# Attention and ternary FFN on eight cores: the order of ScalarE's work in the normalization, and when the first query weights and x are asked for

**Trace summary.** How to read it: one execution, slowest core, us unless ns; L and a number is a source line. 1 busy time by engine, 2 the same in 40 slices (tenths; PEclk the granted TensorE clock), 3 DMA queues, 4 the chain that set the end, 5 groups by cost and what they waited for, 6 DMA issues and landing times.

```text
span 2617.8 us, 39235 instructions; the slowest of 8 cores (2607.7 to 2617.8 us)
## 1 busy us (share of the span) xinstructions
PE 2546.4 (97%) x14368; PEld 1284.9 (49%) x14368; DVE 1284.6 (49%) x2114; ACT 1203.3 (46%) x1127; POOL 373.3 (14%) x451
## 2 busy tenths in 40 slices
PE   5979999999999999999999999999999999999998
PEld 2534455555555555555555444444444444444443
DVE  3355355655555555556666423667667660101011
ACT  4657344444444444557776401544545443323231
POOL 0000000000000000000000000554554551000000
PEclk9989999999999999999999999999999999999999
DMA  8553613223331325522432567656565568867581
GB/s 202 164 142 129 170 58 89 85 66 86 90 89 29 101 65 121 149 76 54 94 82 53 131 109 153 109 87 111 101 117 109 103 115 211 180 139 153 97 177 41
DMA packets 114379, 290.46 MB, mean 111 GB/s; under 512 B 10896, under 2 KB 52368, under 8 KB 109584
## 3 DMA queue, kind: packets, MB, share of 16 engines
q0 software_dynamic: 38000, 163.60, 34.0%
q1 hardware_dynamic: 72736, 99.18, 12.0%
q10 hardware_dynamic: 3456, 25.17, 3.0%
HBM read 358.68 MB, written 63.44 MB: 161 GB/s over the span
## 4 chain that ended last, share of the span: by engine, by line
PE 94%; DMA 2%; DVE 2%; issue 1%; ACT 1%; ACTq 0%; DVEq 0%
PE sc L537 13%; PE pa L391 12%; PE sc L613 10%; PE pa L387 9%; PE pa L481 5%; PE pa L496 5%; PE pav L418 5%; PE pa L537 5%; PE sc L411 5%; PE pav L461 4%; PE pa L613 4%; PE sc L391 3%; PE sc L387 3%; PE sc L515 3%; PE pav L537 3%; PE pav L613 2%
## 5 line engine op out<-in xcount | busy, mean ns | idle before, releaser
L1018 ACT ACTIVATE AR<-AR 128x2048 f16<-128x2048 bf16 (+1 forms) x192 | 360.4, 1908 | 293.0 <-DMA AR<-wd 202.4
L1011 ACT COPY AR<-pav 128x1024 bf16<-128x1024 bf16 x190 | 192.5, 1013 | 440.4 <-PE pav L418 440.4
L391 PE MATMUL pa<-AR 128*128 128x512 bf16 x1536 | 366.3, 379 | 0.9 <-ACT AR L944 0.9
L537 PE MATMUL sc<-AR 128*128 128x512 f16 x1552 | 341.3, 379 | 1.2 <-DVE AR L859 1.2
L723 DVE CUSTOM_DVE_ANT_0 sc<-sc,MASK 128x1920 f32<-128x1920 f32 x128 | 277.2, 2165 | 131.0 <-PE sc L411 129.3
L613 PE MATMUL sc<-AR 128*128 128x512 bf16 x1280 | 286.7, 379 | 0.0
L387 PE MATMUL pa<-AR 128*128 128x512 bf16 x1152 | 274.5, 379 | 0.0
L1002 ACT ACTIVATE AR<-sc,smx 128x2176 bf16<-128x2176 f32 x128 | 266.3, 2080 | 8.3 <-DVE smx L726 7.9
L537 PEld LDWEIGHTS sc<-AR 128*128 128x128 f16 x1552 | 151.7, 98 | 184.7 <-issue 1.7
L905 DVE TENSOR_TENSOR AR<-AR,SIL 128x512 f32<-128x512 f32 x32 | 22.0, 687 | 400.6 <-ACT SIL L1091 400.6
L391 PEld LDWEIGHTS pa<-AR 128*128 128x128 bf16 x1536 | 139.9, 98 | 137.5 <-issue 1.4
(11 more groups left out here) (120 smaller groups left out, 2947.6 us busy)
## 6 DMA issues: line engine op xcount, KB each, us to landing
AR<-wg POOLq DMA_DIRECT2D x64, 512.0 KB, 5.2
AR<-wu POOLq DMA_DIRECT2D x64, 512.0 KB, 6.0
AR<-wd POOLq DMA_DIRECT2D x64, 512.0 KB, 7.5
AR<-x_tm ACTq DMA_DIRECT2D x16, 1024.0 KB, 6.1
d_v<-AR SPq DMA_DIRECT2D x24, 512.0 KB, 3.0
d_k<-AR SPq DMA_DIRECT2D x24, 512.0 KB, 6.3
AR<-d_k POOLq DMA_DIRECT2D x16, 768.0 KB, 5.9
AR<-d_v POOLq DMA_DIRECT2D x16, 768.0 KB, 7.4
```

The costliest lines, as they stand in the source:

```text
L391: mm = e.matmul(bank, AR[:, w0:w0 + 128], tokens(0, b if kind == "k" else 4 + b, k), start=(k == 0), stop=(k == DC - 1))
L537: mm = e.matmul(BANK[m % 8], f16(w0 + k * 128, 128), a[:, k], start=(k == 0), stop=(k == 7))
L1018: e.sign(out, AR[:, w0:w0 + 2048]).then_inc(s_sign, 1)
```

**Timings so far.**

- median of 3 runs: 2619.02 us (2619.01 to 2620.36)
- profiled execution: 2619.31 us, span of the slowest core 2617.8 us
- cores: 2607.7 to 2617.8 us, granted clock 0.993 to 0.995
- PE busy: 2546.4 us (97%)
- DVE busy: 1284.6 us (49%)
- ACT busy: 1203.3 us (46%)
- POOL busy: 373.3 us (14%)
- DMA: mean 111 GB/s

**Computes.**

```python
xn = _layernorm(x, axis=-1)          # x: 2 x 4096 x 2048, float32
# attention: 16 heads of 128, causal, window 2048
q, k, v = xn @ Wq, xn @ Wk, xn @ Wv
attn = softmax(masked(q k^T) / sqrt(128)); s = (attn v) @ Wo
# ffn: H = 8192
def rms_norm(x):         return (x - mean(x)) / sqrt(var(x) + 1e-8)
def activation_quant(x): s = 127 / max(abs(x)); return clip(round(s * x), -128, 127) / s
def ternary_matmul(x, w): return x @ sign(w).T
xq = activation_quant(rms_norm(xn))
f = ternary_matmul(silu(ternary_matmul(xq, W_g)) * ternary_matmul(xq, W_u), W_d)
x = x + s * silu(f)
```

**Change tried.** ScalarE's loop over the tiles evicts tile i's transposes before it normalizes tile i+1 from tile 2 on (before: for tile 2 alone). The root of tile i+1 is taken just before its normalization for i from 2 to 6; from then on the root of tile i+2 follows the evictions of the projections. Casts and evictions of the quantized tiles come last in the loop and one tile later than before, and their stores too. VectorE takes tile i+2's statistics before it rounds tile i, and the small per-tile columns have three buffers instead of two. x of tile i+4 is asked for as soon as tile i+1 is normalized, up to tile 18; from tile 19 on when tile i's subtraction is done, as before. The first quarter of the query weights is no longer loaded in one piece when x of tile 17 has landed, but by head in four pieces, behind x of tiles 8, 10, 12 and 14; its first use waits for all four.

```diff
--- before.py
+++ after.py
@@ -250,9 +250,9 @@
         MASK = sb("MASK", [128, 4224], BF16)
         SIL = sb("SIL", [128, 2 * 512], F32)
         IDN = sb("IDN", [128, 128], BF16)
-        bn6 = sb("bn6", [128, 2 * 24], F32)
-        bn2 = sb("bn2", [128, 2 * 2], F32)
-        cols = sb("cols", [128, 2 * 10], F32)
+        bn6 = sb("bn6", [128, 3 * 24], F32)
+        bn2 = sb("bn2", [128, 3 * 2], F32)
+        cols = sb("cols", [128, 3 * 10], F32)
         scol = sb("scol", [128, 8], F32)
         smx = sb("smx", [128, 2 * 4], F32)
         SC = stk.enter_context(nc.psum_tensor("sc", [128, 5 * 512], F32))
@@ -369,6 +369,8 @@
                 if k0 == 0:
                     if (kind, g) == ("k", 0):
                         e.wait_ge(s_wk0[sub], 16)
+                    elif (kind, g) == ("q", 0):
+                        e.wait_ge(s_w[base], 64)
                     else:
 
                         e.wait_ge(s_w[base], 16 * (n if base == WA else n + 1))
@@ -629,7 +631,7 @@
 
             def statistics(i):
 
-                rg = i % 2
+                rg = i % 3
                 b6, b2, c0 = rg * 24, rg * 2, rg * 10
                 xt = x_buf(i)
                 var = bn2[:, b2 + 1:b2 + 2]
@@ -688,10 +690,10 @@
             for i in range(CT):
                 if i + 1 < CT:
                     scales(i + 1)
+                if i + 2 < CT:
+                    statistics(i + 2)
                 if i >= OT0:
                     rounding(i)
-                if i + 2 < CT:
-                    statistics(i + 2)
 
             def evict(u):
                 b = u // 4
@@ -913,7 +915,7 @@
                 e.dma_start(out=x_buf(i), in_=x_tm[i * 128:(i + 1) * 128, :]).then_inc(s_x[i % 3], 16)
 
             def normalize(i):
-                c0, n0 = (i % 2) * 10, xnb_col(i % 2)
+                c0, n0 = (i % 3) * 10, xnb_col(i % 2)
                 e.wait_ge(s_nb, i + 1)
                 if i >= 2:
                     e.wait_ge(s_tn, i - 1)
@@ -921,7 +923,7 @@
                              bias=cols[:, c0:c0 + 1], scale=cols[:, c0 + 4:c0 + 5]).then_inc(s_xn, 1)
 
             def roots(i):
-                c0 = (i % 2) * 10
+                c0 = (i % 3) * 10
                 sd = cols[:, c0 + 2:c0 + (3 if i < OT0 else 4)]
                 e.wait_ge(s_var, i + 1)
                 e.activation(sd, sd, AF.Sqrt).then_inc(s_sd, 1)
@@ -966,28 +968,41 @@
             normalize(0)
             u = 0
             for i in range(CT):
-                if i == 2:
-
+
+                if i >= 2:
                     evict_xn(i)
+                if 2 <= i <= 6:
+
+                    roots(i + 1)
+                if i + 1 < CT:
                     normalize(i + 1)
-                else:
-                    if i + 1 < CT:
-                        normalize(i + 1)
+                if i < 2:
                     evict_xn(i)
                 while u < evicted_after(i):
                     evict(u)
                     u += 1
+                if i == 0:
+                    e.wait_ge(s_xn, 1)
+                    load_x(3)
+                if i + 1 < OT0:
+                    e.wait_ge(s_xn, i + 2)
+                    load_x(i + 4)
+                if i == 0 or 6 <= i < CT - 2:
+                    roots(i + 2)
+                if i >= OT0 + 2:
+                    evict_xq(i - 2)
                 if i > OT0:
-                    evict_xq(i - 1)
-                if i >= OT0:
-                    quantized(i)
-                if i + 3 < CT:
+                    quantized(i - 1)
+                if OT0 <= i < CT - 3:
+
                     e.wait_ge(s_xn, i + 1)
-                    if i >= OT0:
-                        e.wait_ge(s_xc, i - OT0 + 1)
+                    e.wait_ge(s_xc, i - OT0 + 1)
                     load_x(i + 3)
-                if i + 2 < CT:
-                    roots(i + 2)
+            evict_xq(CT - 2)
+            quantized(CT - 1)
+            while u < quantized_at(CT - 1):
+                evict(u)
+                u += 1
             evict_xq(CT - 1)
             while u < UNIT0:
                 evict(u)
@@ -1115,8 +1130,9 @@
                 while b < UNIT0 // 4 and ORDER0.index(4 * b + 3) < evicted_after(i):
                     spill(b)
                     b += 1
-                if i > OT0:
-                    store_xq(i - 1)
+                if i >= OT0 + 2:
+                    store_xq(i - 2)
+            store_xq(CT - 2)
             store_xq(CT - 1)
 
             e.wait_ge(s_xn, CT)
@@ -1290,9 +1306,12 @@
                 e.wait_ge(s_x[c % 3], 16 * (2 + c // 3))
                 e.dma_start(out=AR[:, WA + c * 2048:WA + (c + 1) * 2048],
                             in_=wk[0, :, c * 2048:(c + 1) * 2048]).then_inc(s_wk0[c], 16)
-
-            e.wait_ge(s_x[2], 16 * 6)
-            load_quarter("q", 0)
+            for c in range(4):
+
+                i = 8 + 2 * c
+                e.wait_ge(s_x[i % 3], 16 * (i // 3 + 1))
+                e.dma_start(out=AR[:, WX + c * 2048:WX + (c + 1) * 2048],
+                            in_=wq[0, :, c * 2048:(c + 1) * 2048]).then_inc(s_w[WX], 16)
             load_quarter("k", 1)
 
             e.wait_ge(s_xn, CT)
```

**Forecast.** TensorE, 97% busy, was taken to bound the kernel. Start 8 us plus late stage 17 us (27 us less about 10 us given back) made 25 us, 2594 us; predicted 2593 us, range 2580 to 2605.

**After the run.** Change in run time: +0.46%.

| | before | after |
|---|---|---|
| median of 20 runs | 2619.33 us | 2640.11 us |
| ratio to before | | 1.0046 (1.0026 to 1.0065) |
| profiled execution | 2619.31 us | 2620.28 us |
| span of the slowest core | 2617.8 us (core 5) | 2618.7 us (core 2) |
| repeated, 12 runs beside 24 of before | 2621.64 us | 2622.0 us |

Nothing was gained where 26 us had been forecast. The medians are over all runs, the ratios over those alone in which no die ran slow, and in 7 of the 13 such runs of the changed kernel behind the first ratio one or more pairs of neighbouring cores had a mean granted clock of 0.982 to 0.985 and took 2630 to 2644 us, while the cores at 0.993 to 0.995 took 2611 to 2621 us, in these runs and in the others alike.

A forecast was written before the change was run, and what follows sets the result against it.

The forecast's parts named there:

- given-back part: Late stage: ScalarE's nearly 10 us per tile and an 11.5 us x loop leave about 10 us of gain lost.
- late gain of 27 us: Late stage: waits of 11.14, 4.58 and 4.64 us and 6.5 us of slow matmul groups go, together 27 us.
- 17 us of net gain: Late stage: what remains of 27 us after about 10 us is given back over four or five tiles.
- slower outcome: x loop stays at 15 to 16 us per tile, start gains nothing, further 10 us stall: 2629 us; slower 0.02.
- 6.5 us from matmul groups: Late stage: matmul groups at 6.22, 5.04 and 6.10 us instead of 3.62 us, counted as 6.5 us of gain.
- The start: First 60 us: evicting tile 4's transposes before normalizing tile 5 gives 7.6 us, earlier x perhaps 1 us; taken as 8 us.
- The query weights: Late stage, tile 18: weights compete with its x; in four pieces where DMA is half busy, TensorE's 11.14 us wait goes.

**Why the prediction was wrong.**

I had forecast 26 us faster; the change made no difference that can be measured (2622.0 us against 2621.64 us on one chip, ratio 1.0002, 0.9991 to 1.0013). A first comparison had 1.0046 (1.0026 to 1.0065), with pairs of neighbouring cores at a granted clock of 0.982 to 0.985 in 7 of the runs of the changed kernel; they did not recur when it ran 12 times more, a run of the kernel before had such a pair too, and their cause is open.

**Main cause.** The new order of ScalarE in tiles 16 to 23, with the cast of the quantized tile at the end of its loop, costs some 19 us, all that the rest of the change gains. With the order of these tiles put back on ScalarE, VectorE and the stores, the kernel took 2603.1 us (ratio to before 0.9933, 17.6 us faster). With the eviction of the quantized transposes and the cast moved ahead of the next normalization on ScalarE, and nothing else, it took 2601.4 us (0.9917). The tiles from 16 on take 14.3 us each in the changed kernel (transposes of quantized tiles at 158.03 and 258.12 us, seven steps) and 11.3 us before (177.09 and 256.28 us); over the eight cores 13.7 to 14.3 us against 11.3 to 11.4 us.

**The step that failed: what closes the loop per tile.** For the given-back part I had named one loop, x asked for after the subtraction, landing, statistics, subtraction, and priced it at 11.5 us a tile; the tiles ran at 14.3 us in another loop, for which my sum had no term. X was not what they waited for: VectorE's waits for x in this stretch sum to some 7 us. The cast closes two other loops, and the diff shows both. Its result is what TensorE transposes just ahead of the next tile's transposes, and TensorE frees with them the one buffer into which ScalarE casts; and the cast frees the one buffer into which VectorE subtracts. Moved to the end of ScalarE's loop, it stands behind everything that depends on the cast before it. The waits of the changed kernel from 150 to 260 us (in total, times, longest; L672 is the subtraction, L935 the cast, `pa` L420 the transposes of the quantized tile, `pav` L420 those of the normalized one, L954 their eviction):

```profile
DVE AR L672 <- ACT AR L935: 34.9, 7, 9.5
PEld pa L420 <- issue: 31.0, 7, 6.4
PE pa L420 <- ACT AR L935: 27.7, 7, 5.9
ACT AR L954 <- PE pav L420: 22.6, 7, 3.9
```

Each of the three waits for another once per tile: VectorE 34.9 us and TensorE 27.7 us for the cast (line 935), and ScalarE 22.6 us for the transposes that TensorE can only start behind the cast. One turn of the loop, first VectorE and then ScalarE, in the same timeline:

```profile
172.66 1.28 DVE L672 TENSOR_SCALAR AR<-AR,bn 128x2048 f32<-128x2048 f32 x1 [4.03 <-ACT AR L935]
...
176.95 1.28 DVE L685 TENSOR_SCALAR AR<-AR,cols 128x2048 int32<-128x2048 f32 x1
...
178.85 2.47 DVE L640 BATCH_NORM_STATS2 bn<-AR 128x6 f32<-128x512 f32 x4 [0.23 <-DMA AR<-x_tm]
...
186.61 1.29 DVE L672 TENSOR_SCALAR AR<-AR,bn 128x2048 f32<-128x2048 f32 x1 [4.07 <-ACT AR L935]
```

```profile
170.63 1.92 ACT L935 ACTIVATE AR<-AR 128x2048 f16<-128x2048 int32 x1
...
178.77 2.09 ACT L922 ACTIVATE AR<-MASK,cols 128x2048 bf16<-128x2048 f32 x1 [0.37 <-DVE cols L662]
...
182.63 0.20 ACT L929 ACTIVATE cols<-cols 128x2 f32<-128x2 f32 x1 [0.80 <-DVE cols L652]
182.77 1.93 ACT L961 COPY SIL<-pa 128x1024 bf16<-128x1024 bf16 x2
184.58 1.92 ACT L935 ACTIVATE AR<-AR 128x2048 f16<-128x2048 int32 x1
```

The cast ends at 172.55 us; rounding takes VectorE to 178.2 us; only then come the scales that the normalization needs (178.77 us), then the statistics, the root (182.63 us), the eviction (182.77 us) and the next cast (184.58 us). From cast to cast 13.95 us, with no transfer of x on the way that costs more than 0.23 us. TensorE's side closes at the same time: transposes at 172.81 us, eviction at 176.48 us, normalization at 178.77 us. ScalarE's own work in this turn, 9.3 us where I had counted nearly 10 us, does not set the pace; its order does. The Trainium skill, in "PSUM — Partial Sum Buffer", section "Engine vs sequencer instructions", says that ScalarE's queue is strictly first in, first out. The trace agrees: the integers are ready at 178.2 us, and their cast runs at 184.58 us, behind a root that waits 0.80 us for VectorE.

**The late gain of 27 us was read from too few tiles.** I took the tiles with waits of 11.14, 4.58 and 4.64 us, 15 to 16 us each, as the pace before. Over all seven steps it was 11.3 us, since the last five, 8.7 to 11.3 us each, ran without such waits. So a loop of 11.5 us, my own price, already meant that only the stall at tile 18, TensorE's wait of 11.14 us, would go. My sum gave 17 us of net gain to a stage that it priced at the old pace. The slower outcome that I had named, the x loop at 15 to 16 us a tile and no gain at the start, is not what happened either: the start kept its gain.

**Clock.** I had expected 6.5 us from matmul groups slowed by a lower clock (5.04 to 6.22 us instead of 3.62 us), which were to go with the waits. The slow stretches moved: in the changed kernel 16 transposes take 1.87 us behind waits of 4 to 6 us and 1.05 us behind two of the three shorter ones, and the mean granted clock of 150 to 260 us is 0.88 against 0.89. The Trainium skill, in "TensorE: Matmul & The Clock Gate", section "What's actually happening", says that the array runs at half rate when it has been idle. The trace agrees for the direction: all transposes at 1.86 to 1.87 us follow a wait, though two of the seven waits have transposes at 1.05 us behind them.

**The start was right.** I had forecast 8 us there. The 16 matmuls that waited 5.78 us for ScalarE and took 5.48 us start without a wait, and TensorE is busy 36.3 us of the first 60 instead of 29.7 us. The last transposes ahead of the first quantized tile come 7.5 us sooner (148.34 instead of 155.84 us in the slowest cores; 1.2 to 9.0 us sooner over the eight). The start alone, with the late order and the query weights of before, gave 11.3 us (2608.2 us, ratio 0.9957), somewhat more, since the stall at tile 18 fell from 11.14 to 5.29 us with it. That this comes from asking for x sooner is argued from the diff, not shown by a run.

**The query weights were right in mechanism, too large in size.** I had counted the whole stall of 11.14 us for them. It does go when they come in pieces. But in pieces on the kernel before they gave 5.8 us (2617.6 us, ratio 0.9978, 2.4 to 9.2 us): x between 60 and 150 us landed in 7.3 us instead of 4.9 us, and new waits of 2.54, 0.54 and 3.46 us arose. Behind the new start, where x is asked for a step sooner, they are worth 6.3 us (ratio 0.9933 with them, 0.9957 without), where the new start had already halved the stall.

**The sum as it was.** Start 11.3 us and weights 6.3 us, late order minus some 19 us, together nothing that can be measured.

**What to carry to other kernels.**

Before an instruction is moved to the end of an in-order list, follow its result once round: who reads it, whose buffer it frees, and which of their products the same list waits for ahead of it. If the way leads back, the loop's length is the sum over all engines on it, not the work of the busiest one. And take the pace of a stage over all its steps, first to last, before a wait in two of them is counted as a gain.

**What the runs showed of the hardware.**

In runs of the same program pairs of neighbouring cores (0 and 1, 2 and 3, 4 and 5, 6 and 7) shared a lower mean clock: 0.982 to 0.985 with spans of 2630 to 2644 us, next to cores at 0.993 to 0.995 with 2611 to 2621 us. Of the 20 runs of the changed kernel in the first comparison 7 show this and nothing lower, and none of its 12 on another occasion; why stays open. One run of the kernel before (2633 us) and one with the late order put back (2620 us) show such a pair too.

Loads of x of 1,024 KB took 4.9 us from issue to landing (median of seven, 60 to 150 us) in the kernel before, and 7.3 us (median of six) with the four pieces of the query weights, 512 KB each, spread over the same stretch; those that go to the third buffer took 5.3 and 7.0 us (medians of four).

Once the eviction of the quantized transposes stood ahead of the cast, ScalarE waited four times, 17.4 us in total, for a store of 512 KB from one buffer. The two longest waits, 5.07 and 5.90 us, follow stores that were issued 5.5 and 4.8 us after their data were ready, behind another store in SyncE's list. That the place of the store in that list, or a second buffer, would remove the wait is read from this, not tried.
